# Two layers of cross attention: ScalarE's copy of a group's value sums moved from step 12 to step 11 in the first layer

**Profile.** One profiled execution on the slowest core, in us unless ns is written; L12 is line 12 of the kernel. 1 busy time (PEld: TensorE's weight loads), 2 busy tenths in 40 slices (PEclk: granted clock), 3 DMA queues, 4 the chain that ended last, 5 costly groups with the idle time before them and its releaser, 6 DMA issues.

```text
span 838.7 us, 18625 instructions
## 1 busy us (share of the span) xinstructions
PE 762.2 (91%) x5872; PEld 421.7 (50%) x5872; DVE 615.6 (73%) x1569; ACT 533.4 (64%) x1139; POOL 358.4 (43%) x829
## 2 busy tenths in 40 slices
PE   6999999878888888888888888899999999999996
PEld 4666766524454444444454444445545545455453
DVE  6444444388978888888879888777787887878871
ACT  2444443337767777676777777767667667667674
POOL 1222222236657665676657566633232332323321
PEclk9999999869999999999999999999999999999998
DMA  8999999953333325243433431233332232332311
GB/s 244 333 315 300 299 313 336 315 198 99 90 108 100 123 80 158 65 117 93 137 99 104 138 96 52 64 107 94 99 89 79 80 88 72 87 84 76 87 29 28
DMA packets 94348, 114.80 MB, mean 137 GB/s; under 512 B 8349, under 2 KB 73885, under 8 KB 94237
## 3 DMA queue, kind: packets, MB, share of 16 engines
q1 hardware_dynamic: 94260, 113.72, 45.0%
HBM read 59.80 MB, written 49.96 MB: 131 GB/s over the span
## 4 chain that ended last, share of the span: by engine, by line
PE 55%; issue 21%; POOL 8%; ACT 8%; DVE 7%; SPq 1%; DMA 1%; POOLq 0%; ACTq 0%; DVEq 0%
PE pv_bank L746 16%; PE by_key L728 14%; PE by_query L699 10%; ACT probs L933 6%; PE by_key L733 4%; PE pv_bank L756 3%; POOL probs L474 3%; DVE probs L1102 3%; PE misc L792 2%; POOL probs L530 2%; DVE fused L1073 1%; ACT sums L951 1%; PE misc L783 1%; PE misc L811 1%; PE misc L812 1%
## 5 line engine op out<-in xcount | busy, mean ns | idle before, releaser
L933 ACT ACTIVATE probs<-by_key 128x512 f32<-128x512 f32 x400 | 219.4, 590 | 62.4 <-PE by_key L728 49.1
L728 PE MATMUL by_key<-qs,ks 120*128 120x256 bf16 x1280 | 229.3, 276 | 7.2 <-DVE mx L1073 1.7
L699 PE MATMUL by_query<-ks,qs 96*128 96x512 bf16 x640 | 207.8, 386 | 4.2 <-DVE mx L1073 4.2
L933 ACT ACTIVATE probs<-probs 128x512 f32<-128x512 f32 x240 | 144.6, 622 | 70.8 <-DVE probs L1102 62.6
L746 PE MATMUL pv_bank<-probs,vtile 128*32 128x256 f32 x2560 | 171.1, 385 | 0.8 <-ACT probs L933 0.8
L1076 DVE TENSOR_REDUCE mx<-by_query 128x2 f32<-128x870 f32 x160 | 168.9, 1056 | 0.0
L728 PEld LDWEIGHTS by_key<-qs,ks 120*128 120x128 bf16 x1280 | 99.8, 98 | 136.6 <-issue 66.4
L517 POOL TENSOR_TENSOR weighed<-weighed,mask_sb 128x64 f32<-128x64 f32 x80 | 23.4, 292 | 266.7 <-DVE weighed L1086 266.7
L1065 DVE TENSOR_REDUCE mx<-by_query 128x2 f32<-128x154 f32 x320 | 100.9, 315 | 38.7 <-PE by_query L699 34.5
L746 PEld LDWEIGHTS pv_bank<-probs,vtile 128*32 128x32 f32 x2560 | 67.1, 109 | 85.8 <-issue 32.5
L1073 DVE CUSTOM_DVE_ANT_0 fused<-by_query,ctx_sb 128x435 bf16<-128x435 f32 x160 | 92.0, 604 | 0.0
(11 more groups left out here) (117 smaller groups left out, 955.7 us busy)
## 6 DMA issues: line engine op xcount, KB each, us to landing
ks<-k_stack SPq DMA_DIRECT2D x80, 288.0 KB
k_stack<-probs SPq DMA_DIRECT2D x48, 384.0 KB, 4.3
qs<-q_stack SPq DMA_DIRECT2D x80, 144.0 KB
sem_k_dram<-probs SPq DMA_DIRECT2D x16, 512.0 KB, 4.6
sem_k<-sem_k_dram SPq DMA_DIRECT2D x12, 512.0 KB, 5.2
k_stack<-probs SPq DMA_DIRECT2D x48, 96.0 KB, 3.1
q_stack<-probs SPq DMA_DIRECT2D x24, 192.0 KB, 2.2
q_stack<-q_parts SPq DMA_DIRECT2D x24, 192.0 KB, 3.2
```

The costliest lines, as they stand in the source:

```text
L699: mm = pe.matmul(by_query_bank[j % 2][:, t, :], qs[0:MROW, g, j, t * P:(t + 1) * P], ks[0:MROW, g, j, :], start=True, stop=True)
L728: mm = pe.matmul(o[:, c * S:(c + 1) * S], ks[0:KROWS, g, j, k * P:(k + 1) * P], qs[0:KROWS, g, j, :], start=(not here or c == 0), stop=not ...
L933: act.activation(place, src, ACT.Exp, scale=SCALE).then_inc(probs_ready.sem, 1)
```

**Old kernel.**

| what | before |
|---|---|
| median of 3 runs | 839.09 us (838.68 to 839.71) |
| the profiled execution's own time | 840.47 us |
| its span | 838.7 us |
| TensorE matmul busy | 762.2 us (91%) |
| VectorE busy | 615.6 us (73%) |
| ScalarE busy | 533.4 us (64%) |
| GpSimd busy | 358.4 us (43%) |
| in 200 to 300 us (first layer): TensorE, VectorE, ScalarE, GpSimd busy | 86.94, 84.14, 74.11, 64.42 us of 100 |
| in 600 to 800 us (second layer): the same | 197.32, 162.17, 139.65, 58.27 us of 200 |

**Computes.**

```python
logits   = einsum('bhqd,bhkd->bhqk', q_h, k_h) * scale          # text
text_out = einsum('bhqk,bhkd->bhqd', softmax(logits), v_h)
scores   = einsum('bhqd,bhkd->bhqk', q_h, ip_k_h) * scale       # image
fused    = scores + 0.5 * sem[:, None]                          # first layer only
ip_probs = softmax(fused) * spatial_mask[None, None, :, None]   # mask: first layer only
ip_out   = einsum('bhqk,bhkd->bhqd', ip_probs, ip_v_h)
out      = (text_out + ip_out) @ Wout + bout + hidden_states
```

**Modification.**

`ACT_COPY` of the first layer goes from 12 to 11. No exponential stands at step 11, so ScalarE's list becomes, from step 10 on: exponential of half 5, copy of the sums, exponentials of halves 3, 6, 7 and 4. Before, the copy stood between those of 6 and 7.

```diff
 EXP_AT = ((8, 2, 4, 12, 15, 10, 12, 14), (0, 2, 4, 6, 8, 10, 12, 14))
-ACT_TAKE, ACT_COPY, ACT_HI = ((6, 6), (12, 10), 15)
+ACT_TAKE, ACT_COPY, ACT_HI = ((6, 6), (11, 10), 15)
```

**Outcome.** New time over old: 0.9714, so faster.

The changed kernel takes 815.35 us (median of 4 runs, 813.98 to 816.22) against 839.19 us: a ratio of 0.9714, 95% interval 0.9698 to 0.9731. It is faster by 23.8 us, more than was forecast and outside the range. The profiled execution took 813.98 us, its span is 812.2 us (before 840.47 and 838.7).

The account below looks back on a forecast made before the run. In the first layer no engine is full, each waits for another; once TensorE comes sooner, VectorE's own queue is the limit. 839.1 us less VectorE's 14.5 us wait for query scores gives about 825 us, range 819 to 832.

Parts of the forecast that it names:

- The main cause: First layer: TensorE stands before the turn until ScalarE's copy ends, 1.09 us each, near 40 us; not all expected back.
- costs ScalarE little: First layer: the copy's 0.37 us delays half 3's exponential but eats ScalarE's 0.49 us idle; half 6 hardly moves.
- the group that the forecast was read from: First-layer group: product ends 304.06, copy 306.05, TensorE stands 1.06 us; 40 groups taken at about 8.4 us each.
- the second layer gains nothing: Second layer: keeps its order, so no gain.
- VectorE's wait for query scores: First layer: what comes back, 17.4 us over 29 waits less a start-up wait of 2.9, is 14.5 us.
- the start-up wait: VectorE's waits for query scores: one wait of 2.9 us, subtracted from 17.4 us.
- held up again soon behind an earlier turn: Group read: next score banks wait for VectorE's sums until 305.71; VectorE's 0.37 us idle closes, then its queue limits.
- The check by ScalarE's chain: First layer: without the copy between halves 6 and 7 ScalarE gains at most 0.37 us, 40 x 0.37 = 14.8 us.
- the two sums: First-layer gain: 14.5 us from VectorE's waits for query scores, 14.8 us from ScalarE's chain.
- The feared side: First layer: late product delays copy, halves 3 and 6, score copy; 0.15 us per group, 6 us more, 845 us; slower 0.04.

**Why the forecast named the right cause and too small a gain.**

The forecast was 825 us, 819 to 832; the kernel took 815.35, faster by 23.8 us where 14.5 were expected.

The main cause is the one named: TensorE works its list in order, and in the first layer it stood before the turn of the value sums (its transpose of what ScalarE copies) until ScalarE's copy came, 42.4 us in 39 recorded turns, 1.09 each. With the copy a step sooner this stand is gone. Two runs show that it is the cause: with the copy moved, but the turn still held until the exponential of half 6 was done, TensorE stood 0.86 us a turn and the kernel took 832.54 us; with the copy unmoved, but the turn put behind the next scores in TensorE's list, it took 823.84 us; the kernel before took 840.3 us beside them. The Trainium skill says on its page "TensorE: Matmul & The Clock Gate", in the section "The mechanism", that matmuls run as a strict queue without reordering. The traces agree: where the turn kept its place in the list, the next group's score products started right behind it, at 306.37 us behind a turn at 306.10 before, at 297.38 behind one at 297.00 after.

That the copy, put in front of the exponentials of halves 3 and 6, costs ScalarE little: right in the group that the forecast was read from. The copy started 1.14 us after the start of the last product of probabilities and values (295.11 to 296.25), before GpSimd's sum for half 3 was there, and the exponentials of halves 3, 6, 7 and 4 follow without a gap.

That the second layer gains nothing: right, 268.39 us between the same two copies in both traces.

The forecast held that of TensorE's stand, near 40 us in the layer, only as much comes back as VectorE idles for it, and counted as that "VectorE's wait for query scores" alone, 14.5 us. This sum is the step that failed. To count VectorE's waits was sound: over the whole first layer they fell by 22.0 us, where the layer shrank by 24.5 in the traces. But the sum was not complete. VectorE's wait for the second layer's query part (once an item, a batch in one layer, TensorE projects it, ScalarE copies it and VectorE subtracts) was put at nothing without a reason, though the view from which the 17.4 us for query scores were taken, 180 to 512 us, had it too:

```profile
DVE q_rest L1116 <- ACT q_parts L994: 8.2, 6, 1.4
```

Over the whole layer it is 9.6 us in 7 items. The projection comes right behind the turn, and VectorE's idle of 1.37 us before the subtraction held the whole 1.06 us by which the turn came late. The wait went to nothing with the change, stayed at 9.6 us where the copy was moved in groups 0, 3 and 4 alone, and went where it was moved in groups 1 and 2 alone. Also, the window that was added up was too short. The forecast took 8.4 us for a group, but an item of five groups takes 46.5 us, 9.3 a group, and VectorE divides the first layer's last sums only at 555 us; over all of it the wait for query scores is 17.4 us without the start-up wait, and 16.0 of them closed. 16.0 and 9.6, less 3.6 by which VectorE's wait for key scores grew, are the 22.0 us.

One group's reading stood for all forty. In the plain group that was read, group 3 of an item, VectorE idled 0.37 us behind the turn. The forecast expected TensorE to be held up again soon behind an earlier turn, there by VectorE's sums; in the changed kernel it is held up in this group by VectorE's maximum and ScalarE's score copy:

```profile
299.17 0.39 PE L699 MATMUL by_query<-ks,qs 96*128 96x512 bf16 x1 [0.19 <-DVE mx L1073]
...
300.05 0.39 PE L728 MATMUL by_key<-qs,ks 120*128 120x256 bf16 x2 [0.49 <-ACT probs L940]
```

Where a projection stands behind the turn, TensorE has work of its own first, and VectorE idled 0.86 us (output projection, group 1) and 1.37 us (query projection, group 2). From copy to copy the plain groups gave back 0.16 to 0.47 us, the one that was read 0.16, and the two with a projection 1.16 and 1.27 us, 2.43 of the 3.38 us of an item. With the copy moved in those two alone the kernel was 13.8 us faster, for 14.0 us less of TensorE's stand; moved in the other three alone, 8.0 us faster for 25.4 us less.

The check by ScalarE's chain, "at most 0.37 us, 40 x 0.37 = 14.8", was no bound. It counted the copy's own duration, which leaves the place between two exponentials, and took ScalarE's idle for fixed. But ScalarE, too, stood still for work that came late from TensorE and VectorE. Over the first layer before:

```profile
ACT probs L933 <- DVE probs L1102: 60.7, 71, 1.6
...
ACT q_parts L994 <- PE misc L812: 8.6, 7, 1.2
...
ACT probs L940 <- PE by_key L728: 5.8, 8, 0.8
```

The wait before the copy of the projection (8.6 us) is gone after the change, that before the score copies (5.8) is 1.3 us, and that for VectorE's sums (60.7) is 41.7. That the two sums agreed was chance.

The feared side was a copy that waits long for the product in front of halves 3 and 6 and delays the score copy behind them. ScalarE does wait more for the product, 9.3 us in 27 waits over the first layer against 1.9 before, but it did not cost time as a whole: in the group that was read it waited 0.25 us and then still stood 0.69 us for GpSimd's sum, and the wait before the score copies shrank instead of growing.

**What to carry to other kernels.**

When an engine with an ordered list stands for a small copy, the stand delays what is behind it in that list, and what that costs depends on who waits there: here 13.8 us came back for 14.0 us of stand in the groups with a projection behind the turn, and 8.0 for 25.4 in the others. To size what comes back, list every wait of the engine that the others wait for over the whole stage, with those that come only once an item, and not one typical group. An engine's idle time that depends on the stand is no reserve and no bound. The section "Optimization Strategy" on the page "Perfetto Trace Analysis" of the Trainium skill asks for where such a list begins, to find the gaps of the engine that limits and what blocks each. Here one of VectorE's three large entries (9.6 us) was passed over and made most of the error, with the part of the stage behind the window.

There is a second remedy where the copy cannot be moved: putting other work of the waiting engine in front of it gave 16.5 us, where moving the copy gave 23.8.

**What was not expected of the hardware.**

Nothing of a new kind: the granted clock of TensorE is 1.00, its upper level, over the first layer's stretches (190 to 562 us before, 189 to 536.5 after), and the copy takes 0.36 to 0.39 us in every kernel. Two things stay open: whether the 2.0 us by which the change in two groups (13.8) and that in the other three (8.0) together miss the whole (23.8) are more than their uncertainty, and how much of the 7.8 us that stayed with the copy moved but the turn held (832.54 against 840.3) belongs to ScalarE's new order.
